# Second attention: the norms' shifts on the vector engine, and the scattered writes drawn together

## Chip, cores and metric

The kernel runs on one core of a Trainium2 chip. Its time is the device time of one execution in microseconds, the median of several; a profiled execution gives the trace.

## What is computed

Two transformer layers on x of 32 x 256 rows of 128 numbers, f32. T = 8192 rows in all.

```python
x = L0_attn_x
xn = _layernorm(x)
x = x + attention0(xn) + experts0(xn)    # 16 heads; top-1 of 8 experts, hidden 512
xn = _layernorm(x)
x = x + attention1(xn) + experts1(xn)    # banded, span 32, its output normed; top-2 of 8 and a shared expert
```

The second layer's attention multiplies scores by a band mask instead of a softmax, and norms its output rows with a weight and a bias:

```python
qkv = xn @ W_qkv + b_qkv
scores = einsum('bid,bjd->bij', q, k) / sqrt(C * 32)
scores = scores * band_mask(T=256, span=32)
out = einsum('bij,bjd->bid', scores, v)
return (out - mean) * rsqrt(var + 1e-5) * ln_w + ln_b
```

The second layer's experts take, for every row, the two largest of 8 gate logits; a shared expert (two products with a SiLU between) is added for all rows.

## The kernel before

The program is a row of blocks, each ended by a barrier of all engines: norms and projections of layer 0, its attention, the table stage, its experts, the second attention, the second experts, the final sum. The change is in the table stage and in the second attention.

Every engine runs its own instructions in order and waits on semaphores; the order in the code is the order on the engine. `row_statistics` makes the mean and variance of 512 rows (4 x 128) on DVE; GpSimd makes from them the factor rs = (var + eps) ** -0.5 and the shift -mean * rs; ScalarE then scales rows by both.

**Table stage.** From the counts of rows that each expert has, DVE makes the tables of blocks (`table_parts`, in three parts). GpSimd fills a tile with rows that mark padding (`pad_fill`), scatters one such tile behind each of the eight experts' rows (`pad_rows`: eight indirect DMAs, then a wait until they have landed), and makes the two masks of the second attention by five instructions on mdiag and mcross. DVE ends with an addition to b2x (L986), ScalarE loads small weights.

**Second attention.** 16 tiles of 512 rows (NT = 16, SUB = 4 groups of 128). A loop over 80 steps runs on each engine: step i is fifth p = i % 5 of tile k = i // 5 (SLICES = 5). Two things go on in a step. As long as i < 16, the rows of tile i are made ready: the sum of x, the first attention's projected output and the first experts' rows (`add_experts` on GpSimd, `project` on TensorE, `first_sum` on DVE, with the statistics), deviation (`deviation` on GpSimd), norm (`norm` on ScalarE, two tiles ahead), transpose, copy of the transpose, gate logits and their copy (`copy_logits`). pX is one buffer: TensorE's transpose of the next tile waits for the copy of the logits. In all 80 steps the attention and the shared expert of tile k go on, a fifth in each step:

- p = 0: queries, keys, values; DVE takes the statistics of the output of tile k-1 (`out_statistics`) and the values.
- p = 1, 2: first product of the shared expert; ScalarE's SiLU. At p = 1 GpSimd makes the deviation of the output of tile k-1 (`out_deviation`), at p = 2 ScalarE scales it, behind the SiLU (`norm_out`).
- p = 3: scores, masked on DVE (`mask`); half of the shared expert's second product.
- p = 4: the other half; the product of masked scores and values (`attend`), which waits for `norm_out` of tile k-1, since pO is one buffer; DVE finishes tile k-1 (`finish`) and adds the shared expert (`add_shared`).

Routing (largest two logits, ranks among the rows of one expert) is done for each half of the rows in steps 8 to 11 and 16 to 19 on DVE and TensorE, and at p = 3 and 4 of tiles 2 and 4 (ROUTE_AT); `count_hits` on TensorE uses pO and so waits for `norm_out` of the tile before. It gives every row its place in the experts' order.

The 128 scatters (`scatter`, L1693) write the normed rows to these places on GpSimd's queue: 64 groups of rows, once for each of the row's two experts, in two halves. At m = 32 and 96 the tag of every row is rewritten, and that waits until all scatters before have landed. The loop on GpSimd:

```python
if p == 1 and k >= 1:
    out_deviation(k - 1)
if i == NT - 4:
    pad_fill(pool)
if i >= 16:
    for m in range(2 * (i - 16), 2 * (i - 16) + 2):
        scatter(m)
```

So step 16 to step 79 issue two scatters each, ten from one `out_deviation` to the next. Behind the loop stand the last `out_deviation`, `pad_rows` with its wait, and the wait for the scatters; then the block ends, and the second experts load the rows.

Of the kernel before, what the change touches and what calls it, by code (L numbers as in the profile page):

```python
# [106 lines left out]
def layer_kernel(nc, x, Wq, bq, Wk, bk, Wv, bv, Wo, bo, gate0_w, gate0_b, w1_0, b1_0, w2_0, b2_0,  # L107
# [23 lines left out]
    with ctx:  # L131
# [6 lines left out]
        def sem(name):  # L138
            return ctx.enter_context(nc.semaphore(name))
# [299 lines left out]
        def blocks(pre, calls, free, start, xs, eb, bs, nb, room, ph):  # L439
# [27 lines left out]
            def pad_rows(pool):  # L467
                pool.wait_ge(r_pad, calls + 1)
                for e in range(E):
                    pool.indirect_dma_start(  # L470
                        out=xs, out_offset=bass.IndirectOffsetOnAxis(pad[:, e:e + 1], 0),
                        in_=fill[:, e, :], in_offset=None).then_inc(r_dma, 16)
                pool.wait_ge(r_dma, 16 * (E + 1) * (calls + 1))

            def table_parts(dve):
# [43 lines left out]
                    link(dve.tensor_tensor(ebf[:], ebf[:], past[:, :, E - 1], ALU.mult))  # L519
                    link(dve.tensor_tensor(bs[:], bsf[:], ebf[:], ALU.add))  # L520
                return block_counts, block_experts, block_starts
            return pad_fill, pad_rows, table_parts

# [420 lines left out]
        with ExitStack() as ph:  # L946
# [5 lines left out]

            block = ph.enter_context(nc.Block())

            pad_fill, pad_rows, table_parts = blocks("r0", 0, rows0, T, xs0_d, eb0, bs0, NB0, room, ph)

            @block.sync
            def _(sp):
# [29 lines left out]
            @block.gpsimd  # L988
            def _(pool):
                pad_fill(pool)  # L990
                pad_rows(pool)

                link = chain(pool, c_m, 0)
                link(pool.memset(mdiag[:], 1.0))
                link(pool.memset(mcross[:], 1.0))
                link(pool.affine_select(out=mdiag[:], in_=mdiag[:], compare_op=ALU.is_ge, fill=0.0, base=0,
                                        pattern=[[1, P]], channel_multiplier=-1))
                link(pool.affine_select(out=mdiag[:], in_=mdiag[:], compare_op=ALU.is_ge, fill=0.0,
                                        base=SPAN - 1, pattern=[[-1, P]], channel_multiplier=1))
                link(pool.affine_select(out=mcross[:], in_=mcross[:], compare_op=ALU.is_ge, fill=0.0,  # L1000
                                        base=SPAN - 1 - P, pattern=[[-1, P]], channel_multiplier=1))

# [207 lines left out]
        with ExitStack() as ph:  # L1212
# [50 lines left out]
            d_st = sem("d_sts")  # L1263
            d_agg = sem("d_agg")
            d_ve = sem("d_ve")
            d_rs = sem("d_rss")
            d_tag = sem("d_tag")
            d_xn = sem("d_xns")
# [29 lines left out]
            WS = 2 * E  # L1298
            LINKS = 3
            ROUTE_AT = (2, 4)  # L1300

            pad_fill, pad_rows, table_parts = blocks("r1", 1, rows1, TOPK * T, xs1_d, eb1, bs1, NB1, room, ph)

            block = ph.enter_context(nc.Block())

# [142 lines left out]
            def _(act):  # L1448
# [35 lines left out]
                for i in range(SLICES * NT):  # L1484
                    k, p = i // SLICES, i % SLICES
                    if i < NT:
                        copy_xT(i)
                    if p == 0:
                        if k >= 1:
                            act.wait_ge(d_s, 2 * k)  # L1490
                        for n in range(2):
                            act.wait_ge(d_qk, 2 * k + n + 1)
                            act.activation(qkT[:, n, :], pM[:, n, :], ACT.Identity,
                                           bias=bqk1[:, n:n + 1]).then_inc(d_qks, 1)
                    elif p < 3:
                        silu(k, 2 * p - 2)
                        silu(k, 2 * p - 1)
                        if p == 2 and k >= 1:
                            norm_out(k - 1)
                    if i + 2 < NT:  # L1500
                        norm(i + 2)
                    if i < NT:
                        copy_logits(i)
# [3 lines left out]
            def _(dve):  # L1507
                def first_sum(t):
                    q = t % 4
                    dve.wait_ge(d_wo, t + 1)  # L1510
                    dve.wait_ge(d_sum, t + 1)
                    dve.tensor_tensor(rows_of(t), pC[:], rows_of(t), ALU.add).then_inc(d_x1, 1)
                    dve.wait_ge(d_x1, t + 1)
                    if t >= 4:
                        dve.wait_ge(d_rs, t - 3)
                    row_statistics(dve, st[:, t % 2, :, :], mv[:, q, :, :], rows_of(t), d_st, t, settled)\
                        .then_inc(d_agg, 1)

                def take_values(k):
                    dve.wait_ge(d_v, k + 1)  # L1520
# [16 lines left out]
                def out_statistics(k):  # L1537
                    dve.wait_ge(d_o, k + 1)
                    if k >= 2:
                        dve.wait_ge(d_rs2, k - 1)  # L1540
                    row_statistics(dve, st2[:], mv2[:, k % 2, :, :], pO[:], d_st2, k, settled).then_inc(d_agg2, 1)

                def finish(k):
# [56 lines left out]
                tables = table_parts(dve)  # L1600
                for t in range(3):
                    first_sum(t)
                for i in range(SLICES * NT):
                    k, p = i // SLICES, i % SLICES
                    if i + 3 < NT:
                        first_sum(i + 3)
                    if p == 0:
                        if k >= 1:
                            out_statistics(k - 1)
                        take_values(k)  # L1610
                    elif p == 3:
                        mask(k)
                        if k in ROUTE_AT:
# [22 lines left out]
                    if i in (31, 36, 41):  # L1636
                        tables[(31, 36, 41).index(i)]()
                out_statistics(NT - 1)
                finish(NT - 1)

            @block.gpsimd
            def _(pool):
# [5 lines left out]
                def deviation(t):  # L1648
# [2 lines left out]
                    if t >= 4:  # L1651
                        pool.wait_ge(d_xn, t - 3)
                    pool.tensor_tensor(rs[:, q, :], mv[:, q, :, 1], eps[:], ALU.add).then_inc(d_ve, 1)
                    pool.wait_ge(d_ve, 3 * t + 1)
                    pool.tensor_tensor(rs[:, q, :], rs[:, q, :], mhalf[:], ALU.pow).then_inc(d_ve, 1)
                    pool.wait_ge(d_ve, 3 * t + 2)
                    pool.tensor_tensor(shift[:, q, :], mv[:, q, :, 0], rs[:, q, :], ALU.mult).then_inc(d_ve, 1)
                    pool.wait_ge(d_ve, 3 * t + 3)
                    pool.tensor_tensor(shift[:, q, :], zero[:], shift[:, q, :], ALU.subtract).then_inc(d_rs, 1)

                def out_deviation(k):
                    s = k % 2
# [1 line left out]
                    if k >= 2:  # L1664
                        pool.wait_ge(d_on, k - 1)
                    pool.tensor_tensor(rs2[:, s, :], mv2[:, s, :, 1], eps[:], ALU.add).then_inc(d_ve2, 1)
                    pool.wait_ge(d_ve2, 3 * k + 1)
                    pool.tensor_tensor(rs2[:, s, :], rs2[:, s, :], mhalf[:], ALU.pow).then_inc(d_ve2, 1)
                    pool.wait_ge(d_ve2, 3 * k + 2)
                    pool.tensor_tensor(shift2[:, s, :], mv2[:, s, :, 0], rs2[:, s, :], ALU.mult).then_inc(d_ve2, 1)  # L1670
                    pool.wait_ge(d_ve2, 3 * k + 3)
                    pool.tensor_tensor(shift2[:, s, :], zero[:], shift2[:, s, :], ALU.subtract).then_inc(d_rs2, 1)

                def tags(i, n0, n):

# [26 lines left out]
                for i in range(SLICES * NT):  # L1702
# [6 lines left out]
                        out_deviation(k - 1)  # L1709
                    if i == NT - 4:  # L1710
                        pad_fill(pool)
                    if i >= 16:
                        for m in range(2 * (i - 16), 2 * (i - 16) + 2):
                            scatter(m)
                out_deviation(NT - 1)
                pad_rows(pool)
                pool.wait_ge(d_sc, 16 * TOPK * NS)

        experts("x1", 1, xs1_d, y1_d, eb1, bs1, NB1, NB0)
# [123 lines left out]
```

## Time and profile before

| | us |
|---|---|
| median of 3 runs | 1690.1 (1683.86 to 1692.0) |
| profiled execution, its own time | 1683.17 |
| its span, first to last instruction | 1681.4 |
| TensorE busy in the span | 1416.9 |
| GpSimd (POOL) busy | 1063.9 |
| DVE busy | 1098.2 |
| ScalarE (ACT) busy | 924.6 |

The shares of busy time are means over stages that differ. The second attention lies between about 988 and 1354 us of the span. In the rows further down, a row of the timeline has the start in us, the duration in us, engine, line, operation, what it writes and reads, and in brackets the idle time of the engine ahead of it and who ended it. PE is TensorE, PEld its weight loads, POOL GpSimd, SP the engine that issues plain loads.

### The profile page before, as it was taken

Reading aid. Unit: us, or ns where it says so; the run is one execution under the profiler, and the core shown is the slowest. Engines: PE = TensorE matmul, PEld = TensorE weight load, DVE = VectorE, ACT = ScalarE, POOL = GpSimd, SP = SyncE. Lnnn points to the kernel's source line nnn. Section 1 sums busy time; section 2 is a strip of 40 time slices with the busy share of each in tenths; the row PEclk is TensorE's granted clock in tenths of the full one; section 3 lists DMA queues with packets and bytes.
Section 4 is the critical chain, followed back from the end, with each engine's and each line's share of the span. In section 5 each row is a group of like instructions: output and inputs, shape, how many; then the busy total and the mean of one; then the engine's idle time right before and its main releaser. Section 6 shows DMA issues by size and latency. Waiting matters only on the chain. (4 is left out here: it accounts for less than half of the span.)

```text
span 1681.4 us, 41351 instructions
## 1 busy us (share of the span) xinstructions
PE 1416.9 (84%) x14738; PEld 1089.8 (65%) x14739; DVE 1098.2 (65%) x1833; ACT 924.6 (55%) x1565; POOL 1063.9 (63%) x827
## 2 busy tenths in 40 slices
PE   7849999999999999997199958887978579999970
PEld 5535666666666666664199956765656479999970
DVE  5558999999999999995365634643724323333329
ACT  7718888888888888885044425522323234444430
POOL 7614888888888888889344435535776734444440
PEclk9959999999999999998599978988989889999995
DMA  7962333333333333310633334200111112222228
GB/s 228 304 188 63 82 86 89 88 86 87 87 87 83 83 85 83 84 28 16 187 89 100 89 110 156 65 29 32 40 41 39 43 57 66 67 65 66 63 57 295
DMA packets 113324, 155.15 MB, mean 92 GB/s; under 512 B 18080, under 2 KB 84896, under 8 KB 108576
## 3 DMA queue, kind: packets, MB, share of 16 engines
q1 hardware_dynamic: 88352, 115.03, 25.2%
q0 software_dynamic: 13600, 28.45, 5.2%
q10 hardware_dynamic: 11232, 9.73, 1.8%
q8 instruction: 96, 1.57, 0.4%
q14 instruction: 44, 0.36, 0.1%
HBM read 95.33 MB, written 57.82 MB: 91 GB/s over the span
## 5 line engine op out<-in xcount | busy, mean ns | idle before, releaser
L871 ACT ACTIVATE Ex<-pB 128x512 f32<-128x512 f32 x512 | 524.4, 1104 | 108.4 <-PE pB L682 105.1
L912 POOL TENSOR_TENSOR V<-Ex,R 128x4096 f32<-128x4096 f32 x64 | 479.9, 7498 | 76.1 <-DVE R L793 76.1
L771 DVE TENSOR_REDUCE mg<-pA 128x128 f32<-128x2048 f32 x128 | 289.5, 2261 | 14.7 <-PE pA L665 11.8
L787 DVE TENSOR_REDUCE Z<-Ex 128x64 f32<-128x2048 f32 x128 | 290.8, 2274 | 5.4 <-ACT Ex L871 5.2
L682 PEld LDWEIGHTS pB<-qk 72*128 72x128 bf16 x2048 | 157.9, 97 | 122.7 <-issue 1.6
L1066 POOL DMA_INDIRECT y_d<-x1yb,x1xb x136 | 130.6, 960 | 152.9 <-DVE x1yb L1181 81.3
L677 PE MATMUL pB<-mh,identb 128*128 128x512 bf16 x512 | 198.1, 387 | 14.7 <-ACT Ex L871 2.4
L682 PE MATMUL pB<-qk 72*128 72x128 bf16 x2048 | 199.0, 219 | 0.0
L677 PE MATMUL pB<-ml,identb 128*128 128x512 bf16 x512 | 194.3, 379 | 0.0
L692 PE MATMUL pO<-V,Vh 128*8 128x128 f32 x4096 | 161.1, 278 | 12.0 <-POOL V L912 12.0
L1693 POOL DMA_INDIRECT xs_d<-d_xn,d_idx x128 | 127.9, 1000 | 41.8 <-issue 40.1
L665 PE MATMUL pA<-qk 72*128 72x128 bf16 x2048 | 140.6, 223 | 10.9 <-DVE mg L771 10.9
L1089 PE MATMUL x1pU<-x1xT,x1w1s 128*128 128x128 f32 x1088 | 146.0, 277 | 0.7 <-ACT x1xT L1126 0.7
L1100 PE MATMUL x1pY<-w2T,x1hT 128*128 x1088 | 143.8, 275 | 0.0
L1181 DVE COPY x1yb<-x1pY 128x128 f32<-128x128 f32 x136 | 39.7, 292 | 159.2 <-issue 80.1
L665 PEld LDWEIGHTS pA<-qk 72*128 72x128 bf16 x2048 | 118.5, 100 | 37.7 <-issue 27.8
L1089 PEld LDWEIGHTS x1pU<-x1xT,x1w1s 128*128 128x128 f32 x1088 | 133.3, 193 | 1.9 <-ACT x1xT L1126 0.9
L1100 PEld LDWEIGHTS x1pY<-w2T,x1hT 128*128 128x128 f32 x1088 | 132.4, 192 | 0.3 <-issue 0.2
L1138 ACT ACTIVATE x1hT<-x1pU 128x512 f32<-128x512 f32 x136 | 81.4, 598 | 85.6 <-PE x1pU L1089 72.1
L1066 POOL DMA_INDIRECT y_d<-x0yb,x0xb x72 | 69.2, 961 | 88.4 <-issue 45.0
L692 PEld LDWEIGHTS pO<-V,Vh 128*8 128x8 f32 x4096 | 88.0, 90 | 39.9 <-POOL V L912 12.8
L677 PEld LDWEIGHTS pB<-mh,identb 128*128 128x128 bf16 x512 | 49.5, 97 | 70.7 <-ACT Ex L871 69.6
(250 smaller groups left out, 2295.9 us busy)
## 6 DMA issues: line engine op xcount, KB each, us to landing
qk<-qs_d SPq DMA_DIRECT2D x96, 192.0 KB
qk<-ks_d SPq DMA_DIRECT2D x96, 192.0 KB
x1xb<-xs_d SPq DMA_DIRECT2D x136, 64.5 KB
f_ye<-y_d SPq DMA_DIRECT2D x16, 512.0 KB, 4.3
qs_d<-parts SPq DMA_DIRECT2D x16, 384.0 KB, 3.0
ks_d<-parts SPq DMA_DIRECT2D x16, 384.0 KB, 3.1
x0xb<-xs_d SPq DMA_DIRECT2D x72, 64.5 KB
xn_d<-xn SPq DMA_DIRECT2D x16, 258.0 KB, 3.3
```

Of the source, the lines that this page charges most:

```text
L665: ins = nc.tensor.matmul(pA[:, c, :], qk[:, s, 1, kc * HT + tok:kc * HT + tok + P], qk[:, s, 0, qh * HT + tok:qh * HT + tok + P], start=Tr ...
L677: nc.tensor.matmul(pB[:, g % 2, :, :], identb[:], m[:, j, :].unsqueeze(1).broadcast_to([P, BG, P]), start=(i == 0), stop=False, skip_group ...
L682: ins = nc.tensor.matmul(pB[:, g % 2, c, :], qk[:, s, 1, kc * HT + tok:kc * HT + tok + P], qk[:, s, 0, qh * HT + tok:qh * HT + tok + P], s ...
L692: ins = nc.tensor.matmul(pO[32 * c:32 * c + DK, g, :], Vh[:, s, kc * B + BG * g + c, :], En[:, j % 2, BG * g + c, :], start=(kc == 0 and g ...
L771: dve.tensor_reduce(mg[:, :, g], pA[:].rearrange("p b q -> p q b"), AX.X, ALU.max).then_inc(b_red, 1)
L787: dve.tensor_reduce(Z[:, q], Ex[:, j, q, :], AX.X, ALU.add).then_inc(b_sum, 1)
L871: act.activation(Ex[:, j, :, BG * g:BG * (g + 1)].rearrange("p q b -> p b q"), pB[:, g % 2, :, :], ACT.Exp).then_inc(b_exp, 1)
L912: pool.tensor_tensor(En[:, j % 2, :, :].rearrange("p b q -> p q b"), Ex[:, j, :, :], R[:, j % 2, :].unsqueeze(2).broadcast_to([P, P, B]), ...
L1066: pool.indirect_dma_start(out=y, out_offset=bass.IndirectOffsetOnAxis(xb[:, q, D:DR].bitcast(U32), 0), in_=yb[:, q, :], in_offset=None).th ...
L1089: ins = nc.tensor.matmul(pU[q % 2][:, c // 2, c % 2 * P:(c % 2 + 1) * P], w1s[:, q % 4, c * P:(c + 1) * P], xT[:, q % 2, :], start=True, s ...
L1100: ins = nc.tensor.matmul(pY[q % 2][:].unsqueeze(1), hT[:, q % 2, c, :], w2L[:, bass.ds(e, 1), c, :], start=(c == 0), stop=(c == HC - 1))
L1693: pool.indirect_dma_start(out=xs1_d, out_offset=bass.IndirectOffsetOnAxis(idx[:, i, n:n + 1], 0), in_=xn[:, n, :], in_offset=None).then_in ...
```

## The change

1. `pad_rows` no longer waits; the wait is a function of its own, `pads_written`. In the table stage it is called behind the masks, in the second attention at the end.
2. For both norms of the second attention GpSimd makes the factor alone, by two instructions; DVE makes the shift by one instruction, `first_shift` and `out_shift`. DVE's reuse of the statistics' buffer now waits for the scaling on ScalarE.
3. `norm_out` runs at p = 3 instead of p = 2. `out_shift` runs on DVE at p = 2.
4. Three scatters a step from step 16 on (PER_STEP), until all 128 are issued, instead of two.
5. `pad_rows` of the second layer is called in step 62 (80 - PADS_AT).

```diff
@@ blocks
+            def pads_written(pool):
                 pool.wait_ge(r_dma, 16 * (E + 1) * (calls + 1))
@@ table stage, gpsimd, behind the masks
+                pads_written(pool)
@@ second attention
+            PER_STEP = 3
+            PADS_AT = 18
@@ scalar
-                        if p == 2 and k >= 1:
-                            norm_out(k - 1)
+                    elif p == 3 and k >= 1:
+                        norm_out(k - 1)
@@ vector
                     if t >= 4:
-                        dve.wait_ge(d_rs, t - 3)
+                        dve.wait_ge(d_xn, t - 3)
...
+                def first_shift(t):
+                    q = t % 4
+                    dve.wait_ge(d_pw, t + 1)
+                    dve.scalar_tensor_tensor(shift[:, q, :], mv[:, q, :, 0], -1.0, rs[:, q, :],
+                                             ALU.mult, ALU.mult).then_inc(d_rs, 1)
+
+                def out_shift(k):
+                    s = k % 2
+                    dve.wait_ge(d_pw2, k + 1)
+                    dve.scalar_tensor_tensor(shift2[:, s, :], mv2[:, s, :, 0], -1.0, rs2[:, s, :],
+                                             ALU.mult, ALU.mult).then_inc(d_rs2, 1)
...
                     if k >= 2:
-                        dve.wait_ge(d_rs2, k - 1)
+                        dve.wait_ge(d_on, k - 1)
...
                 for t in range(3):
                     first_sum(t)
+                    if t >= 1:
+                        first_shift(t - 1)
                 for i in range(SLICES * NT):
                     k, p = i // SLICES, i % SLICES
+                    if i + 2 < NT:
+                        first_shift(i + 2)
                     if i + 3 < NT:
                         first_sum(i + 3)
                     if p == 0:
                         if k >= 1:
                             out_statistics(k - 1)
                         take_values(k)
+                    elif p == 2 and k >= 1:
+                        out_shift(k - 1)
...
                 out_statistics(NT - 1)
+                out_shift(NT - 1)
                 finish(NT - 1)
@@ gpsimd, deviation (out_deviation alike)
-                    pool.wait_ge(d_ve, 3 * t + 1)
-                    pool.tensor_tensor(rs[:, q, :], rs[:, q, :], mhalf[:], ALU.pow).then_inc(d_ve, 1)
-                    pool.wait_ge(d_ve, 3 * t + 2)
-                    pool.tensor_tensor(shift[:, q, :], mv[:, q, :, 0], rs[:, q, :], ALU.mult).then_inc(d_ve, 1)
-                    pool.wait_ge(d_ve, 3 * t + 3)
-                    pool.tensor_tensor(shift[:, q, :], zero[:], shift[:, q, :], ALU.subtract).then_inc(d_rs, 1)
+                    pool.wait_ge(d_ve, t + 1)
+                    pool.tensor_tensor(rs[:, q, :], rs[:, q, :], mhalf[:], ALU.pow).then_inc(d_pw, 1)
@@ gpsimd, loop
-                    if i >= 16:
-                        for m in range(2 * (i - 16), 2 * (i - 16) + 2):
+                    if i >= NT:
+                        for m in range(PER_STEP * (i - NT), min(PER_STEP * (i - NT + 1), TOPK * NS)):
                             scatter(m)
+                    if i == SLICES * NT - PADS_AT:
+                        pad_rows(pool)
                 out_deviation(NT - 1)
-                pad_rows(pool)
+                pads_written(pool)
```

## Rows read from the trace of the kernel before

**Rows 1.** Windows: length, busy PE, PEld, DVE, ACT, POOL, clock, DMA, GB/s.

```profile
1113.50:1337.40 223.90, 182.06 (x1009) 133.76 (x1007) 98.92 (x272) 65.76 (x130) 151.20 (x182) 0.91 0.12 38
```

**Rows 2.** Lines of POOL, 1113.5 to 1353.9: busy, mean ns, idle before.

```profile
L1693 POOL DMA_INDIRECT xs_d<-d_xn,d_idx x128 | 127.9, 1000 | 41.8 <-issue 40.1 <-POOL d_xn L1676 1.6
...
L1666 POOL TENSOR_TENSOR d_rs<-d_mv,eps 128x4 f32<-128x4 f32 x14 | 3.6, 256 | 41.7 <-DVE d_mv L103 41.5
...
L1676 POOL IOTA d_xn<- 128x32 uint32 x2 | 0.5, 252 | 3.7 <-DMA xs_d<-d_xn,d_idx 3.7
```

**Rows 3.** Timeline of POOL: deviations of tiles 2, 4, 7, 10, 15.

```profile
1113.55 0.19 POOL L1666 TENSOR_TENSOR d_rs<-d_mv,eps 128x4 f32<-128x4 f32 x1 [17.55 <-DVE d_mv L103]
...
1158.09 0.20 POOL L1666 TENSOR_TENSOR d_rs<-d_mv,eps 128x4 f32<-128x4 f32 x1 [9.37 <-DVE d_mv L103]
...
1209.93 0.22 POOL L1666 TENSOR_TENSOR d_rs<-d_mv,eps 128x4 f32<-128x4 f32 x1
...
1211.35 0.20 POOL L1670 TENSOR_TENSOR d_shift<-d_mv,d_rs 128x4 f32<-128x4 f32 x1
...
1257.28 0.20 POOL L1666 TENSOR_TENSOR d_rs<-d_mv,eps 128x4 f32<-128x4 f32 x1 [3.56 <-DVE d_mv L103]
...
1337.43 0.21 POOL L1666 TENSOR_TENSOR d_rs<-d_mv,eps 128x4 f32<-128x4 f32 x1
```

**Rows 4.** Timeline of PE: projections of tiles 7, 8; an attention product.

```profile
1186.78 1.88 PE L1354 MATMUL d_pM<-w1T,wqkv 128*128 128x512 f32 x4
...
1199.28 1.88 PE L1354 MATMUL d_pM<-w2T,wqkv 128*128 128x512 f32 x4
...
1213.51 0.46 PE L1399 MATMUL d_pO<-d_v,d_sm 128*128 128x128 f32 x2 [1.09 <-ACT d_o L1478]
```

**Rows 5.** Timeline of DVE: the end of one tile's statistics, a nameless release.

```profile
1217.09 0.38 DVE L103 BATCH_NORM_AGGREGATE d_mv<-d_st 128x2 f32<-128x6 f32 x4
...
1255.17 0.69 DVE L1556 TENSOR_TENSOR x<-d_pV,x 128x512 f32<-128x512 f32 x1 [5.36 <-remote]
```

**Rows 6.** Timelines of POOL, DVE and SP: the end of the table stage.

```profile
831.00 0.29 POOL L1000 TENSOR_SCALAR_AFFINE_SELECT mcross<-mcross 128x128 f32<-128x128 f32 x1
...
829.19 1.23 DVE L986 TENSOR_TENSOR b2x<-b2x,bo_bc 128x1024 f32<-128x1024 f32 x1 [8.77 <-DMA b1c<-in_L_ffn_b_dram]
...
833.52 0.37 SPq L1053 DMA_DIRECT2D x0xb<-xs_d  x1
```

**Rows 7.** Timeline of DVE: an opening sum.

```profile
1009.98 0.69 DVE L1512 TENSOR_TENSOR x<-d_pC,x 128x512 f32<-128x512 f32 x1 [3.30 <-POOL x L1646]
```

**Rows 8.** Timeline of PE: transposes behind p = 2, tiles 0 to 2.

```profile
1036.86 0.63 PE L1339 MATMUL d_pX<-ident,d_xn 128*128 128x128 f32 x4 [0.60 <-ACT d_lg L1463]
...
1063.24 1.09 PE L1339 MATMUL d_pX<-ident,d_xn 128*128 128x128 f32 x4 [1.99 <-ACT d_lg L1463]
...
1094.20 1.08 PE L1339 MATMUL d_pX<-ident,d_xn 128*128 128x128 f32 x4 [4.32 <-ACT d_lg L1463]
```

**Rows 9.** Windows as in rows 1, behind the last two of rows 8.

```profile
1062.40:1069.20 6.80, 5.96 (x28) 5.99 (x29) 2.87 (x13) 2.84 (x8) 3.17 (x6) 0.50 0.36 117
1093.10:1103.40 10.30, 9.20 (x54) 8.99 (x54) 1.81 (x6) 3.10 (x9) 2.60 (x3) 0.50 0.18 53
```

**Rows 10.** Timeline of ACT: last SiLU of tile 2, norm of tile 14.

```profile
1089.13 0.60 ACT L1470 ACTIVATE d_hT<-d_pH 128x512 f32<-128x512 f32 x1 [0.26 <-PE d_pH L1368]
...
1092.34 1.66 ACT L1453 ACTIVATE d_xn<-x,d_shift,d_rs 128x128 f32<-128x128 f32 x4
```

**Rows 11.** Timeline of DVE: the same multiplication twice.

```profile
1077.30 1.08 DVE L1571 TENSOR_TENSOR b2x<-b2x,d_mark 128x256 f32<-128x256 f32 x1
...
1087.90 0.42 DVE L1571 TENSOR_TENSOR b2x<-b2x,d_mark 128x256 f32<-128x256 f32 x1
```

**Rows 12.** Timelines of DVE and SP: last sum, next stage's first load.

```profile
1342.35 0.69 DVE L1552 TENSOR_TENSOR x<-x,d_o 128x512 f32<-128x512 f32 x1
...
1353.88 45.21 SPq L1053 DMA_DIRECT2D x1xb<-xs_d  x26
```

More of the change, by code:

```diff
@@ L521, in table_parts @@
                 return block_counts, block_experts, block_starts
-            return pad_fill, pad_rows, table_parts
+            return pad_fill, pad_rows, pads_written, table_parts
         with ExitStack() as ph:
@@ L953, in layer_kernel @@
             block = ph.enter_context(nc.Block())
-            pad_fill, pad_rows, table_parts = blocks("r0", 0, rows0, T, xs0_d, eb0, bs0, NB0, room, ph)
+            pad_fill, pad_rows, pads_written, table_parts = blocks("r0", 0, rows0, T, xs0_d, eb0, bs0, NB0, room, ph)
             @block.sync
@@ L1265, in layer_kernel @@
             d_ve = sem("d_ve")
+            d_pw = sem("d_pw")
+            d_pw2 = sem("d_pw2")
             d_rs = sem("d_rss")
@@ L1300, in layer_kernel @@
             ROUTE_AT = (2, 4)
-            pad_fill, pad_rows, table_parts = blocks("r1", 1, rows1, TOPK * T, xs1_d, eb1, bs1, NB1, room, ph)
+            PER_STEP = 3
+            PADS_AT = 18
+            pad_fill, pad_rows, pads_written, table_parts = blocks("r1", 1, rows1, TOPK * T, xs1_d, eb1, bs1, NB1, room, ph)
             block = ph.enter_context(nc.Block())
@@ L1666, in out_deviation @@
                     pool.tensor_tensor(rs2[:, s, :], mv2[:, s, :, 1], eps[:], ALU.add).then_inc(d_ve2, 1)
[L1667 to L1672, printed above, removed]
+                    pool.wait_ge(d_ve2, k + 1)
+                    pool.tensor_tensor(rs2[:, s, :], rs2[:, s, :], mhalf[:], ALU.pow).then_inc(d_pw2, 1)
                 def tags(i, n0, n):
```

## Prediction

> **What bounds the kernel now.** I read the page first: a single core, whose stages have different limits, and a change that touches one of them (the second attention) and the wait that ends the table stage ahead of the first experts. The chain of waits on the page begins in the last stage and says nothing here, so I went to the windows of the second attention. Its last 13 tiles take 223.9 us, in which GpSimd is busy 151.2 and TensorE 182.1 [rows 1]; neither is full, so the order of their waits decides. By lines, GpSimd's time there is 128 scattered writes of 127.9 us with 40.1 us of issue between them, (127.9 + 40.1) / 128 = 1.31 us each, and waits of 41.5 us for the statistics of the second norm [rows 2]. GpSimd works in order: at the second fifth of tile k it computes the deviation of tile k-1, then ten scatters until the next one. I call the start of the deviation of tile k d(k). From d(2) = 1113.55 to d(10) = 1257.28 are 143.7 us, from there to d(15) = 1337.43 80.2 us, 16.0 a tile [rows 3]. Ten scatters and a deviation of four instructions are 13.1 + 2 = 15.1 us: about the pace of the last tiles. TensorE alone needs less: from one tile's first projection to the next, with no wait between, 1186.78 to 1199.28, 12.5 us [rows 4]. So GpSimd sets the pace where DVE or TensorE don't come late, and they do come late (a wait of 5.36 us on DVE, released by nothing that the profile names [rows 5]; 9.37 us on GpSimd for DVE [rows 3]). Ahead of the scatters, in tiles 0 to 2, TensorE sets the pace and waits only where ScalarE holds it up [rows 8].
>
> **The change part by part.**
>
> *The table stage.* GpSimd's five mask instructions now run while the pads land. Before, the last of them began at 831.00 and ended at 831.29, and the next stage's first load was issued at 833.52, 2.2 us later. DVE's last addition ends at 830.42 [rows 6]. The stage will end with DVE: -0.9 us. The bounds are 0, if its experts wait for weights anyway, and 0.9.
>
> *The shift on DVE.* GpSimd's third instruction of a deviation starts 1.42 us after the first [rows 3]; it and the fourth go, 0.20 us each; with their gaps a deviation is about 0.5 shorter. In the opening sums DVE waits 3.30 us for GpSimd's sum of the next tile, which stands behind the deviation [rows 7]; two of the three rounds gate TensorE: 2 x 0.5 = -1.0 us. On DVE a shift is a 128x4 instruction, between the 0.1 of one aggregate (four in 0.38) [rows 5] and the 0.69 of a 128x512 one [rows 12]; I take 0.2, the nearer row. It stands ahead of the next first sum, so it makes DVE wait for GpSimd's power, about 1.4 us behind the statistics. DVE waited for TensorE longer than that in tiles 0 and 1, which covers it; behind it stand the first sum and so TensorE's next output projection. Where routing fills DVE (steps 9 to 12) there is no cover: 4 x 0.2 = +0.8. In the second norm the shift is queued ahead of the mask of the same tile, for which TensorE waits. That costs nothing while the mask has to wait for ScalarE's norm beside it anyway: both need the same power.
>
> A DVE multiplication at 1077.30 took 1.08 us beside GpSimd's sum and its twin at 1087.90 0.42 [rows 11]. The Trainium skill, "SBUF — State Buffer", section "Who interferes with whom", speaks against this part: a DVE instruction with two SBUF inputs and a GpSimd instruction that reads SBUF lock each other out for the whole instruction. By it a shift beside a sum would cost about 0.9 instead of 0.2, the four of them +3.6 and not +0.8; the rows agree that such a lock occurs, and it is part of the third rival.
>
> *The second norm's scaling one fifth later.* In the third fifth of tiles 1 and 2 ScalarE has two SiLUs, this scaling, the next tile's norm and only then the copy of the logits that TensorE's transpose waits for. TensorE waits 1.99 us in tile 1, 4.32 in tile 2, and 0.60 in tile 0, where there is no scaling yet [rows 8]. After both long waits the granted clock is 0.50, for 6.8 and 10.3 us, 5.96 and 9.20 of them busy [rows 9]: the lower of its two levels (1.2 of 2.4 GHz), on which half the work is done, 3.0 and 4.6 us lost. One fifth later ScalarE waited for TensorE, so the scaling fits. Tile 1: the wait falls to 0.60, -1.4, and below it the clock stayed up in tile 0, -3.0. Tile 2: ScalarE's norm can start when the last SiLU ends, 1089.13 + 0.60 = 1089.73, instead of 1092.34 [rows 10]: -2.6. What is left of that wait, 1.7 us, is close to 1.99, so I count half of the clock's 4.6, -2.3. The count of the routing hits needs this scaling and now waits for it: +1.0. Sum -4.4 - 3.9 = -8.3. The bounds: -4.0 without the clock, -10.6 with all of it.
>
> The Trainium skill, "TensorE: Matmul & The Clock Gate", section "What's actually happening", has the throttled clock as the default and activity as what releases it; the two falls of rows 9 behind waits agree. By it, without a count for what remains, tile 2 would lose the clock again and this part be -6.0.
>
> *Three scatters a fifth.* 128 scatters now fill steps 16 to 58, 15 between two deviations instead of 10. From d(2) to d(10) are eight rounds: 120 scatters x 1.31 = 157.2; eight deviations of 1.42 and a gap, 11.6; two waits for landed scatters before the tags are rewritten, (3.7 + 1.6) / 2 = 2.65 each [rows 2], 5.3. The waits for DVE are mostly covered, since five more scatters are 6.5 us: of the longest, 9.37 at d(4) [rows 3], 2.9 remain. Sum 177.0 against 143.7: +33.3. A round is then 22.1 us, and TensorE's 12.5 with late releases or half clock stays under it.
>
> *The last tiles.* Behind d(10) eight scatters and the eight pads remain, 16 x 1.31 = 21 us over two tiles, and TensorE has the pace. From d(7) = 1209.93 to the attention product that it releases, at 1213.51, are 3.6 us [rows 3, 4]; without the two instructions and with DVE's shift 3.4. Four tiles of 12.5 are 50. From the product to the end of its statistics, 1217.09 + 0.38 - 1213.51 = 4.0 [rows 4, 5]. For a clock that is low after the long waits and for late releases while 16 writes last I add 4.5, between 0 and 4 x (16.0 - 12.5) = 14, the excess of before. So d(10) to d(15) takes 3.4 + 50 + 4.0 + 4.5 = 61.9 against 80.2: -18.3.
>
> *The end.* From d(15) = 1337.43 DVE's last sum ended at 1342.35 + 0.69 = 1343.04, 5.6 us; the pads then ran on, and the next stage's load was issued at 1353.88, 16.45 us after d(15) [rows 3, 12]. With the pads done, DVE's sum is the end: 5.6 - 0.5 + 0.2 = 5.3, and 2.2 to the load as in [rows 6]: 7.5, so -8.9.
>
> Sum: -0.9 - 1.0 + 0.8 - 8.3 + 33.3 - 18.3 - 8.9 = -3.3 us. The profiled execution took 1683.2 us (span 1681.4), so 1679.9; the median of the runs shown is 1690.1, 0.4% above that execution, and on it the same change gives 1687. A difference within 0.5%, 8.5 us, a measurement of this kernel can hardly tell from none.
>
> **The rivals.** *Denser scatters make releases later.* For: late releases like that of [rows 5] stand beside scatters, and from d(2) to d(4) [rows 3] the two tiles of before took 22.3 us each with ten a tile. Against: one of them carries half of the routing. If a round takes 24 us instead of 22.1, GpSimd no longer hides TensorE's chain: 8 x 1.9 = +15, in all +12, 1702. It decides from 23.6 us a round; under that the time stays within 0.5%.
>
> *With the scatters over, what they held up recovers.* No allowance in the last tiles (-4.5), the clock stays up in tile 2 (-2.3), nothing left of the 9.37 (-2.9): -13, 1677. For: tiles 0 to 2 show no nameless releases. Against: the first of the last tiles comes out of a long wait.
>
> *The shift on DVE takes back what ScalarE's freed place gives.* DVE's wait for the power, or the lock, before each first sum delays TensorE's next projection by some 0.6 us in 13 steps, +7.8: in all +4.5, 1695, no difference that can be told. Against: DVE's long waits for TensorE there.
>
> **How the numbers follow.** The forecast, a gain of the early tiles and of the end that the front-loaded scatters take back, has 0.48; denser scatters 0.18; recovery 0.22; the shift 0.12. The likeliest one's own range, with its bounds (-4.5 to +9.5 from the last tiles, -2.3 to +4.3 from the clock), is 1680 to 1700. To leave no more than 2 in 10 out the range goes to 1674 and 1702. Faster by over 0.5%: the recovery and the low end of the forecast, 0.25. Slower: denser scatters and the high end, 0.22. Within: 0.53.
>
> **What would show it.** The deviations of tiles 3 to 10 should stand about 22 us apart with no idle on GpSimd, and those from 11 on 12.5 to 14. TensorE's waits of 1.99 and 4.32 us should be gone or below 2, and the clock at 1.00 in tile 1. The first scatter should start some 9 us earlier, and the next stage's load 7 to 8 us after the last deviation. I am wrong if GpSimd waits for DVE in the scatter tiles, if the last tiles keep 16 us, or if DVE's waits before the first sums are for GpSimd.

## The result and the profile after

The changed kernel takes 1700.55 us (median; 1696.22 to 1702.06), the kernel before on the same chip 1683.86: ratio 1.0094, 95% interval 1.0065 to 1.0123. It is slower by 0.9%. The forecast was 3.3 us less. The time lies near the first rival's 1702 and within the range of 1674 to 1702, but partly by luck: both were counted from the 1690.1 us of three runs, and the rival's own difference was +12 where the medians of seven runs each differ by 16.7. The profiled execution took 1702.06 us, span 1700.3, 18.9 more than before.

Below, first the window of the kernel before from d(2) to d(10) and those of the changed kernel from d(2) to d(10) and from d(10) to d(15), columns as in rows 1; then GpSimd's deviations of tiles 2 to 5, 9, 10 and 13 to 15 from its timeline.

```profile
1113.50:1257.28 143.78, 116.82 (x642) 85.74 (x641) 69.81 (x188) 41.42 (x82) 94.70 (x114) 0.90 0.12 38
...
1105.60:1304.20 198.60, 135.25 (x689) 95.62 (x688) 72.29 (x196) 43.49 (x85) 131.12 (x139) 0.83 0.12 40
1304.20:1365.60 61.40, 54.74 (x316) 40.51 (x316) 29.41 (x89) 21.79 (x44) 22.10 (x26) 0.94 0.06 19
```

```profile
1105.60 0.19 POOL L1688 TENSOR_TENSOR d_rs<-d_mv,eps 128x4 f32<-128x4 f32 x1 [12.76 <-DVE d_mv L103]
...
1127.09 0.21 POOL L1688 TENSOR_TENSOR d_rs<-d_mv,eps 128x4 f32<-128x4 f32 x1
...
1161.67 0.19 POOL L1688 TENSOR_TENSOR d_rs<-d_mv,eps 128x4 f32<-128x4 f32 x1 [14.35 <-DVE d_mv L103]
...
1184.82 0.21 POOL L1688 TENSOR_TENSOR d_rs<-d_mv,eps 128x4 f32<-128x4 f32 x1
...
1280.63 0.21 POOL L1688 TENSOR_TENSOR d_rs<-d_mv,eps 128x4 f32<-128x4 f32 x1
...
1304.17 0.21 POOL L1688 TENSOR_TENSOR d_rs<-d_mv,eps 128x4 f32<-128x4 f32 x1
...
1340.72 0.20 POOL L1688 TENSOR_TENSOR d_rs<-d_mv,eps 128x4 f32<-128x4 f32 x1 [8.86 <-DVE d_mv L103]
...
1353.17 0.20 POOL L1688 TENSOR_TENSOR d_rs<-d_mv,eps 128x4 f32<-128x4 f32 x1 [11.17 <-DVE d_mv L103]
...
1365.62 0.20 POOL L1688 TENSOR_TENSOR d_rs<-d_mv,eps 128x4 f32<-128x4 f32 x1 [11.17 <-DVE d_mv L103]
```

Against [rows 3], from the second attention's first instruction (GpSimd's tags, 996.56 before, 998.87 after) d(2) comes 10.3 us earlier; the eight rounds from d(2) to d(10) take 198.6 for 143.7, +54.9; the five last tiles 61.45 for 80.15, -18.7; d(15) to the next stage's load (1371.84) 6.2 for 16.45 [rows 12], -10.2. With 2.3 by which the stage begins later and 0.9 elsewhere that is the 18.9. In the eight rounds TensorE is busy 68% of the time at a granted clock of 0.83, where before it was busy 81% at 0.90; GpSimd is busy 66% in both.

The waits of that stretch (us in total, times, longest) say for what:

```profile
ACT d_qkT L1500 <- remote: 53.5, 6, 20.3
...
POOL d_rs L1688 <- DVE d_mv L103: 35.8, 4, 14.3
...
DVE d_st L98 <- remote: 14.9, 4, 7.1
...
DVE d_v L1542 <- remote: 13.1, 3, 8.5
...
DVE d_total L1602 <- remote: 12.9, 1, 12.9
...
ACT d_hT L1477 <- remote: 11.1, 4, 5.1
```

"Remote" is a release that the profile can't name: at that time it shows no instruction just ended that could have made it. Every instruction that waits so reads what TensorE has written. (Of GpSimd's 35.8, 12.76 stand ahead of d(2).) One is followed in the timelines of PE, DVE and POOL: TensorE counts the routing hits, DVE copies the total, TensorE goes on with it; the last line but one is GpSimd's last scatter of a run of thirty with one deviation in it.

```profile
1135.16 1.15 PE L1416 MATMUL d_pO<-ones,b2x 128*32 128x1 f32 x16 [0.74 <-ACT d_o L1485]
...
1150.37 0.15 DVE L1602 COPY d_total<-d_pO 32x8 f32<-32x8 f32 x1 [12.86 <-remote]
...
1151.02 1.22 PE L1421 MATMUL d_pO<-b2x,below 128*128 128x256 f32 x2 [12.73 <-DVE d_prior L1603]
...
1146.37 0.96 POOL L1711 DMA_INDIRECT xs_d<-d_xn,d_idx  x1 [0.30 <-issue]
1161.67 0.19 POOL L1688 TENSOR_TENSOR d_rs<-d_mv,eps 128x4 f32<-128x4 f32 x1 [14.35 <-DVE d_mv L103]
```

TensorE is done at 1136.31; DVE sees it at 1150.37, 3 us after the scatters have stopped (1147.33). TensorE's chain of that tile is late by this, so the statistics are, and GpSimd, which has run out of scatters, waits 14.35 us.

### The profile page after: what moved, and what is told of

Its sections match the earlier page's. It is cut to its first block and busy times, and to the rows that moved or that the text cites. A ratio compares the mean times of both kernels' runs of the same rounds, so it can differ in the third digit from the quotient of the medians.

```text
span 1700.3 us, 41324 instructions
## 1 busy us (share of the span) xinstructions
PE 1422.1 (84%) x14738; PEld 1088.7 (64%) x14739; DVE 1111.5 (65%) x1865; ACT 923.5 (54%) x1565; POOL 1049.3 (62%) x763
## 5 line engine op out<-in xcount | busy, mean ns | idle before, releaser
L1184 DVE COPY x1yb<-x1pY 128x128 f32<-128x128 f32 x136 | 39.7, 292 | 162.8 <-issue 86.4
L667 PEld LDWEIGHTS pA<-qk 72*128 72x128 bf16 x2048 | 118.6, 100 | 37.7 <-issue 27.8
```

What stands on the lines that cost most here:

```text
L667: ins = nc.tensor.matmul(pA[:, c, :], qk[:, s, 1, kc * HT + tok:kc * HT + tok + P], qk[:, s, 0, qh * HT + tok:qh * HT + tok + P], start=Tr ...
```

## The experiments

Two theories. A: while GpSimd issues scatters densely, TensorE's releases reach DVE and ScalarE late; this change made them denser. B: DVE's shift, queued ahead of its mask, ties TensorE's tile to GpSimd's lateness. From e6 on A is divided: what counts is the length of the unbroken run, the length of the pause, or the mean distance of the scatters. A ratio is to the kernel before on the same chip (its medians lay between 1672 and 1684 us, so ratios are compared, not times). "Nameless" is the sum of all remote waits of the second attention: 96.1 us before, 132.8 after. It comes from one profiled execution of each kernel; how much it varies from one execution to the next was not measured. The distance is the shortest round without a wait, divided by its scatters: 14.60 / 10 = 1.46 us before, 20.79 / 15 = 1.39 after.

**e1, e2, e3, e4: scatters thinner, later, spaced, undivided.**

```diff
e1  PER_STEP 3 -> 2; pad_rows(pool) behind the loop as before
e2  -  if i >= NT: ... scatter(m)        (loop)
    +  for m in range(TOPK * NS): scatter(m)   (behind the loop)
e3     scatter(m)
    +  pool.tensor_tensor(spare[:], eps[:], mhalf[:], ALU.pow).then_inc(d_gap, 1)
    +  pool.wait_ge(d_gap, m + 1)
e4  -  out_deviation on gpsimd
    +  dve.tensor_scalar(rs2, var, EPS, None, ALU.add); dve.reciprocal(rs2, rs2)
```

In e4 DVE makes the second norm's factor as 1 / (var + eps), without the root.

> The changed kernel, but two scatters a fifth and the pads behind the loop, as before: the shifts on DVE, the later scaling and the moved wait alone. Theory A (releases): what TensorE releases reaches DVE and ScalarE late while GpSimd issues scatters back to back, and passes when GpSimd pauses; ten in a row instead of fifteen bring the waits of before back, the early tiles keep their 10 us: 10 to 14 us faster than before, ratio 0.992 to 0.994. Theory B (order): DVE's shift, queued ahead of the mask, carries GpSimd's lateness into TensorE's tile; then the scatter tiles stay slow and the ratio is 1.00 or more.

> The changed kernel with all 128 scatters behind the loop. Theory A: no wait that ends with a nameless release in tiles 3 to 15, and they follow each other every 12.5 to 13 us, d(2) to d(15) in 165 us instead of 260; the 128 scatters then cost 128 x 1.31 = 168 us behind the last deviation, in all some 1770 us. Theory B: the order is unchanged, the tiles stay at 16 us or more, d(2) to d(15) 210 us or more, in all 1815 us or more.

> The changed kernel with a small GpSimd power (128x4, 1.04 us, of constants, result unused) behind every scatter, so that 1.3 to 1.5 us lie between two scatters instead of 0.30. GpSimd then needs 15 x 2.5 + 1.4 = 39 us a tile. Theory A: the gaps let the releases through: nameless waits of DVE and ScalarE fall from some 38 and 65 us to under 10, GpSimd waits for DVE nowhere behind d(2), d(2) to d(10) 310 us, in all about 1810 us. Theory B, and any theory in which the rate of the scatters does not matter: the nameless waits stay as long.

> The changed kernel, with the factor of the second norm on DVE right behind its statistics, as an addition and a reciprocal in place of the power (so the second norm's factor is 1/(var+eps), not its root); GpSimd has scatters and pads alone and no pause but those for the tags. Theory A: with no pause the late releases grow to 10 us and more each, tiles in the scatter stretch take 20 us or more, no faster than the changed kernel by more than 10 us. Theory B, and the step of the prediction in which GpSimd's round of 22 us sets the pace: the tiles fall to 12.5 to 15 us, 40 us or more faster than the changed kernel.

e1: 1671.68 us, ratio 0.994 (0.9916 to 0.9964), nameless 104.8. Three a fifth with the pads within cost some 26 us by the two ratios (1.0094 and 0.994); what is left of the change is a gain.

e2: 1777.28 us in a single run, where A had some 1770 and B 1815 or more. From d(7) to d(15) a tile takes (1273.50 - 1171.02) / 8 = 12.8 us, and nameless waits are down to 3.8, a single one: with the scatters away TensorE's releases are prompt, with the shift where the change put it. That is against B.

e3: 1817.18 us in a single run; no remote wait is left in the stage, though there are as many scatters. From d(3) to d(12) GpSimd never waits for DVE; its own rounds of 37.4 to 39.7 us set the pace.

e4: 1766.34 us, ratio 1.0507 (1.0452 to 1.0562). GpSimd has less to do than in the changed kernel and the kernel is slower still, by some 70 us going by the ratios. The remote waits from 1105 to 1260:

```profile
DVE d_sm L1549 <- remote: 37.9, 2, 33.6
DVE d_st L98 <- remote: 33.5, 2, 23.2
...
ACT d_qkT L1500 <- remote: 32.5, 2, 28.3
...
DVE x L1579 <- remote: 25.0, 2, 17.6
```

In the whole stage 276.8 us, the longest 48.6: without the deviations' breaks scatters stand 1.27 us apart. GpSimd's round can't be what sets the pace here, for it has none; A holds.

**e5 and e8: parts of the change alone.**

```diff
e5  open kernel of before, with
    -  if i >= 16: for m in range(2 * (i - 16), 2 * (i - 16) + 2):
    +  if i >= NT: for m in range(3 * (i - NT), min(3 * (i - NT + 1), TOPK * NS)):
    +  if i == SLICES * NT - 18: pad_rows(pool)
    -  pad_rows(pool)  +  pads_written(pool)   (behind the loop)
e8  e1, with norm_out(k - 1) at p == 2 again
```

> The kernel before with three scattered writes a fifth and the pads within, and nothing else of the change: both shifts still on GpSimd, the second norm's scaling at two fifths. Theory A (late releases): what two a fifth won back on the changed kernel, 29 us, is lost here too, because it needs neither the shift on VectorE nor the scaling's place: about 1710 us (1700 to 1720), and the nameless waits of VectorE and ScalarE add up to over 110 us where they add up to 96 in the kernel before. Theory B (VectorE's shift, put ahead of its mask, ties TensorE's tile to GpSimd's lateness): without that shift the prediction's sums for the scatters and the pads hold, +33.3 - 18.3 - 8.9 = +6 us, 1690 us.

> Two scatters a fifth, pads behind the loop, shifts on VectorE, and the second norm's scaling put back behind the activations of the third fifth: the change without its third, fourth and fifth parts. The prediction gave the scaling's place 8.3 us on tiles 1 and 2 and the shifts about -1: if that holds, the statistics of tile 2 come 4 to 8 us later than in the run of two a fifth (1107.5 there), and the time is 1676 to 1680 us. Rival: the scaling's place is worth nothing, and the 12 us between the run of two a fifth and the kernel before come from the shorter steps on GpSimd (its round of 14.4 us instead of 14.9): 1672 us.

e5: 1705.32 us, ratio 1.0127 (1.0086 to 1.0167), nameless 118.6. The scatters and the pads lose all of the time by themselves, without the shift on DVE: B is out, and so is the prediction's +6.

e8: 1674.4 us, ratio 0.996 (0.994 to 0.9979); d(2) 110.4 us behind the stage's start, 110.9 in e1, 106.7 in the changed kernel, whose code is e1's up to there. The interval overlaps e1's: what the scaling's place is worth by itself is not told by the time.

**e6, e7, e9, e13, e14: pauses among two scatters a fifth.** All are e1 with instructions on GpSimd that only take time:

```diff
e6   + a 128x4 addition (0.25 us) and its wait behind every scatter
e7   + if m % 10 == 4: a 128x4 power (1.05 us) and its wait
e9   + if m % 10 == 4: a 128x4 addition and its wait
e13  + if m % 10 == 9: a 128x4 power and its wait   (right ahead of the deviation)
e14  + if m % 10 == 4: two additions, each with its wait
```

> Two scatters a fifth and the pads behind the loop, as in the run of two a fifth, with one short addition (some 0.2 us and its wait) on GpSimd behind each scatter: scatters stand some 1.57 us apart where they stand 1.27 apart in that run and 2.4 in the run with a power behind each. Ten take 15.7 us, a round with the deviation 17.2. Theory A with releases that pass in any gap somewhat longer than the bare 0.30 us: the nameless waits all but vanish, and thirteen rounds take 13 x 17.2 = 224 us where they took 219: about 1677 us. Theory A with releases that need a gap near 1 us: the nameless waits stay at 100 us or more and the rounds get longer by what was added, 13 x 3 = 39: about 1710 us. The prediction's step, that GpSimd's own round sets the pace: its round goes from 14.6 to 17.2, 13 x 2.6 = +34: about 1705 us, with no nameless waits to speak of on either side.

> Two scatters a fifth and the pads behind the loop, with one power (1.04 us and its wait, some 1.33 us) on GpSimd in the middle of each tile's ten scatters, so that the unbroken runs are five scatters long where they were ten. Theory A (the length of the unbroken run sets how long releases are held up): the longest nameless wait falls from 12 us to some 6, their sum of 105 us to about half, and a round comes to GpSimd's own 14.6 + 1.3 = 15.9: 13 x 15.9 = 207 us for 219, about 1660 us (1655 to 1668). The prediction's step (GpSimd's round sets the pace and its waits for VectorE are few): the pauses are only added, 13 x 1.33 = +17: about 1689 us.

> The run with a pause within ten, with a short addition (0.25 us and its wait) in the place of the power. Theory A as the two runs with gaps have shaped it (any break in the run of scatters lets the held releases through, and five scatters in a row hold nothing up): no nameless waits, and GpSimd's round falls from 15.4 to some 14.65 us, so thirteen rounds take 190 us for 200: 1650 us (1646 to 1655). Rival (a pause must have some length of the order of 1 us): the nameless waits come back to 50 us or more and the time lies at 1665 to 1672 us.

> Two a fifth, pads behind the loop, and the power of the run with a pause within ten moved from the middle of each tile's ten scatters to their end, right ahead of the deviation: the same work on GpSimd and the same mean distance of scatters, 1.54 us, but unbroken runs of ten and one pause of 2.8 us. Theory A by the length of the unbroken run: nameless waits of 60 to 110 us as in the run of two a fifth, and 1672 to 1685 us. Theory A by the mean distance: no nameless waits and 1660 us.

> Two a fifth, pads behind the loop, and two short additions one behind the other (0.25 us each and their waits, some 0.6 us more than bare) in the middle of each tile's ten scatters. If 0.6 us is enough of a pause: no nameless waits, rounds of 14.95 us where the power gave 15.4, and 1655 us (1651 to 1660). If it is too short: 40 to 90 us of nameless waits and 1660 to 1668 us.

e6: 1680.18 us, ratio 0.9982 (0.996 to 1.0005), no nameless waits: shortest rounds of 17.01 us against e1's 14.31, 0.27 more from scatter to scatter, are enough.

e7: 1659.57 us, ratio 0.9859 (0.9826 to 0.9892), no nameless waits, where about half had been expected to stay. GpSimd does 13 powers more than in e1, and the ratio is 0.8 points lower (0.9859 against 0.994). The step followed above in the changed kernel, in e7's timelines of PE, DVE and POOL, beside a pause:

```profile
1125.24 1.15 PE L1418 MATMUL d_pO<-ones,b2x 128*32 128x1 f32 x16 [0.74 <-issue]
...
1127.37 0.15 DVE L1604 COPY d_total<-d_pO 32x8 f32<-32x8 f32 x1 [2.22 <-PE d_pO L1418]
...
1127.79 1.09 POOL L1736 TENSOR_TENSOR d_spare<-eps,mhalf 128x4 f32<-128x4 f32 x1
1129.17 1.03 POOL L1713 DMA_INDIRECT xs_d<-d_xn,d_idx  x1 [0.29 <-POOL d_spare L1736]
...
1219.21 0.22 POOL L1690 TENSOR_TENSOR d_rs<-d_mv,eps 128x4 f32<-128x4 f32 x1
...
1234.58 0.21 POOL L1690 TENSOR_TENSOR d_rs<-d_mv,eps 128x4 f32<-128x4 f32 x1
```

DVE has its total 1.0 us behind the end of TensorE's matmuls (14.1 in the changed kernel) and the release has a name. The last two lines are a round of 15.37 us with no wait in it: now GpSimd's own round does set the pace, as the prediction had it.

e9: 1666.22 us, ratio 0.9908 (0.9891 to 0.9925), nameless 85.4. A's form "any break is enough" failed and its rival came: the same runs of five as in e7, with a shorter pause, hold releases up nearly as in e1.

e13: 1668.37 us, ratio 0.9977 (0.9962 to 0.9991), nameless 22.5: e7's distance, but runs of ten. That is far from the 60 to 110 that the length of the run would give, though not none, and the 1660 us of the mean distance didn't come either: with the same work on GpSimd it takes 213.8 us from d(2) to d(15), e7 209.1, e1 219.2. So neither form came out whole. e14: 1654.3 us, ratio 0.9884 (0.9864 to 0.9904), nameless 20.4, between e9 and e7.

**e10, e11, e12: the changed kernel with pauses.** Behind the fifth and tenth of a tile's fifteen scatters an addition (e10) or a power (e12), or an addition behind the eighth (e11):

```diff
e10  + if m % 15 in (4, 9): pool.tensor_tensor(spare[:], eps[:], mhalf[:], ALU.add) and its wait
e11  + if m % 15 == 7: the same
e12  + if m % 15 in (4, 9): the same with ALU.pow
```

> The changed kernel as it is, three scatters a fifth and pads within, with a short addition on GpSimd behind each tile's fifth and tenth scatter: unbroken runs of five. Theory A: no nameless waits, GpSimd's rounds go as the prediction's sum had them (15 scatters, deviation, two pauses: 21.4 us; eight rounds with the tags some 175 us where the prediction had 177.0 and the changed kernel took 198.6), the last tiles take 61.5 as they did: 1700.6 - 23 = about 1677 us (1672 to 1682). Rival (three a fifth are too much for TensorE's tile, whatever the releases): GpSimd still waits some 20 us for VectorE and the time stays at 1695 to 1702 us.

> The changed kernel with one short addition on GpSimd behind each tile's eighth scatter: unbroken runs of eight and seven. Theory A gives the bounds alone: where a run of eight holds nothing up, as a run of five does, 1674 us; where it holds up as a run of ten does, some 100 us of nameless waits and 1685 to 1695 us.

> The changed kernel with a power (1.04 us and its wait) behind each tile's fifth and tenth scatter. Theory A, with a pause that must be long enough: no nameless waits; GpSimd's round is its bare 20.5 plus two pauses of 1.0 that the run with one pause in ten showed, 22.6; eight rounds with two waits for tags take 187 us where the changed kernel took 198.6 and the prediction had 177.0; the last tiles stay at 61.5: about 1700.6 - 11 = 1689 us (1684 to 1693). Rival (three a fifth hold releases up with any pause): waits above 60 us and a time at or above 1692 us.

e10: 1691.75 us, ratio 1.0055 (1.0039 to 1.0071), nameless 117.9, where short pauses had been expected to leave none and to gain 23 us; the interval overlaps the changed kernel's. e11: 1690.49 us, 1.0068 (1.0045 to 1.009), 103.0, the second of its two cases. e12: 1696.43 us, ratio 1.0129 (1.0106 to 1.0151). None of the three is told apart from the changed kernel by its time. But e12's stretch from d(2) to d(10) is the test of the failed step; its window, and its waits of GpSimd there (the 17.0 stands ahead of d(2)):

```profile
1105.70:1298.90 193.20, 127.19 (x698) 96.42 (x697) 71.10 (x196) 45.27 (x86) 148.70 (x155) 0.81 0.13 41
```

```profile
POOL xs_d L1713 <- issue: 34.1, 102, 4.1
...
POOL d_rs L1690 <- DVE d_mv L103: 17.0, 1, 17.0
...
POOL d_xn L1696 <- DMA xs_d<-d_xn,d_idx: 3.0, 2, 1.5
```

No remote wait stands in that stretch (7.3 us in the whole stage), and no round waits for DVE. 193.2 less 16 pauses of 1.04 (what one added to the shortest round, 15.35 in e7 against 14.31 in e1) is 176.6, where the prediction had 177.0, 2.9 of it waits. The pauses cost nearly what the waits had, so the time doesn't show it; the expected 1689 us was missed.

The runs with scatters beside TensorE's work, in the order of the scatters' distance:

```
kernel    distance us   nameless us   longest run   ratio
e4        1.27          276.8         32            1.0507
after     1.39          132.8         15            1.0094
e5        1.39          118.6         15            1.0127
e11       1.41          103.0          8            1.0068
e10       1.43          117.9          5            1.0055
e8        1.43          106.5         10            0.996
e1        1.43          104.8         10            0.994
e9        1.45           85.4          5            0.9908
before    1.46           96.1         10            1
e14       1.47           20.4          5            0.9884
e12       1.51            7.3          5            1.0129
e13       1.53           22.5         10            0.9977
e7        1.54            0            5            0.9859
e6        1.70            0            1            0.9982
e3        2.50            0            1            one run
```

The nameless waits follow the mean distance more than the length of the run: runs of five stand at both ends. Between 1.45 and 1.54 us a scatter they go from some 90 us to none, but not in strict order (e13 has more than e12), and e13 beside e7 shows that the length of the run has a part of its own.

## Why the prediction was wrong

**The step that failed** is "three scatters a fifth", +33.3. Its terms for GpSimd's work held: 198.6 less the waits for DVE (14.35, 4.62 and 4.10, sum 23.1) is 175.5, where it had 177.0 - 2.9 = 174.1. Wrong was that "the waits for DVE are mostly covered", 2.9 left, and that TensorE's tile "with late releases" stays under a round of 22.1 us. That took the late releases as a fixed delay, which longer rounds cover; they grow with the density of what was to cover them. e12 shows the other side: with the releases prompt the step comes to its sum. GpSimd waiting for DVE in the scatter tiles was the prediction's own sign of being wrong. With +54.9 in the place of +33.3, all else as forecast, the total would have been +18.3; it was +18.9 in the profiled executions, +16.7 by the medians.

**The rival** "denser scatters make releases later" had the mechanism, and nearly the price: 24 us a round, measured 198.6 / 8 = 24.8. The sign for it was in the rows: of some 98 us of nameless waits in the kernel before, 96 lie in the stretch with scatters, and in [rows 5] DVE sees TensorE at 1255.17, 1.5 us after a run of scatters. The prediction saw this sign and gave the rival 0.18; it set against it that one of the slow tiles of before carries half of the routing, and its sum had no term by which releases grow with the density of the scatters.

**Early tiles** (-1.0 and -8.3, shifts and scaling): the sizes came out, in part by luck. d(0) came 1.2 us earlier from the stage's start, the step to d(1) is 28.1 us for 32.5 (-4.3, forecast -4.4), to d(2) 19.8 for 24.5 (-4.7, forecast -3.9). TensorE's waits of 1.99 and 4.32 us [rows 8] are 0.60 and 1.59, as forecast, and the granted clock is 1.00 where the kernel before has 0.86 and 0.80. Timeline of PE of the changed kernel; windows of the kernel before (first two) and of the changed kernel:

```profile
1063.47 0.63 PE L1346 MATMUL d_pX<-ident,d_xn 128*128 128x128 f32 x4 [0.60 <-ACT d_lg L1470]
...
1088.99 0.63 PE L1346 MATMUL d_pX<-ident,d_xn 128*128 128x128 f32 x4 [1.59 <-ACT d_lg L1470]
```

```profile
1055.00:1080.00 25.00, 22.41 (x151) 20.18 (x151) 13.77 (x45) 13.50 (x34) 13.79 (x24) 0.86 0.27 87
1080.00:1105.00 25.00, 19.27 (x119) 16.80 (x117) 11.73 (x46) 12.22 (x32) 10.71 (x21) 0.80 0.08 22
...
1055.00:1080.00 25.00, 23.81 (x178) 20.62 (x177) 19.82 (x72) 16.34 (x41) 13.64 (x17) 1.00 0.30 95
1080.00:1105.00 25.00, 20.95 (x151) 17.29 (x150) 15.88 (x54) 12.62 (x31) 7.42 (x11) 1.00 0.08 22
```

How much of it is the scaling's place is less sure. e5, which has the code of before up to there, and e8, with the scaling back, have the same waits (1.98 us in tile 1; 4.29 and 4.11 in tile 2) but took 29.6 and 29.5 us for the first step, with the clock at 1.00, and 24.6 and 25.0 for the second, with 0.72 and 0.80. So the clock that the prediction gave back in tile 1 (-3.0) had fallen in the one execution that it read and not in these two, and the place is worth 1.4 there. In tile 2 the executions with the scaling at its new place took 19.8 (the changed kernel and e9, the clock at 1.00) to 24.1 us (e1, 0.75), and in most of them the clock fell: the place gives 0.9 to 5.2, and the forecast's -2.3 for the clock came true in the one execution by which it is judged here. The prediction's bound of -4.0 without the clock also leaves out its own +1.0 for the count of the routing hits; with it the bound is -3.0.

**The shift on DVE**: the bare instruction is 0.16 us (forecast 0.2), but not everywhere. DVE's shifts and, last, GpSimd's sum beside one of them, from the timelines of the changed kernel:

```profile
1032.13 1.23 DVE L1529 SCALAR_TENSOR_TENSOR d_shift<-d_mv,d_rs 128x4 f32<-128x4 f32 x1 [1.41 <-POOL d_rs L1681]
...
1067.96 0.16 DVE L1529 SCALAR_TENSOR_TENSOR d_shift<-d_mv,d_rs 128x4 f32<-128x4 f32 x1
...
1032.07 1.27 POOL L1672 TENSOR_TENSOR x<-x,d_room 128x512 f32<-128x512 f32 x1
```

Seven of the first norm's sixteen shifts took 0.85 to 1.23 us, those that start beside such a sum. By the Trainium skill, "SBUF — State Buffer", section "Who interferes with whom", a DVE instruction with two SBUF inputs and a GpSimd instruction that reads SBUF lock each other out, and the trace agrees. The third rival, made partly of this, did not come for another reason: TensorE's projections waited no longer for DVE than before (7.5 us in four waits, 8.6 before), since DVE has time to spare ahead of them. DVE waits for the power 8 times there, 1.4 us at most, as forecast.

**The last tiles**: 61.45 us, forecast 61.9; the last two are 12.45 each. **The end**: 6.2 us, forecast 7.5. **The table stage**: the masks end long before the stage does, as said, but DVE's last addition waits for a load that lands between 829.1 and 833.1 us in these runs; no gain of 0.9 can be seen in that.

## What to carry to other kernels

Look where nameless waits stand in a trace, and what runs beside them: if they keep to a stretch in which GpSimd issues indirect DMAs back to back, the issue rate is part of the cost of every handover from TensorE. There, spreading the issues or putting in a pause (here 1 us in every ten scatters, ratio 0.9859, and 0.9884 with 0.4 us, the two best versions of this study, not told apart) can gain more than the issuing engine loses. When work that disturbs others is moved closer together, price the disturbance by its density and don't let the same work count as the cover of the delay that it makes.

## What the runs showed of the hardware

A scatter of 128 rows holds GpSimd for 1.0 us with 0.3 to the next. With scatters 1.27 to 1.46 us apart, DVE and ScalarE waited up to 48.6 us at a stretch for releases of TensorE that the trace can't name; at 1.54 and more there is no such wait. It is not the bytes: the queues moved 41 GB/s in e7 from d(2) to d(15), without such waits, and 40 in the changed kernel from d(2) to d(10) with them. TensorE's waits for DVE and ScalarE carry names throughout.

The Trainium skill, "Perfetto Trace Analysis", section "Summary: the profiler window per engine type", says of TensorE that the end shown is estimated and that neither the true end nor the way of its release to the other engines is in the profile. So by that page the delay can lie in the matmuls' end or in the release. The wait of 20.3 us in the changed kernel points to the release; timelines of PE, DVE, ACT and, last, POOL:

```profile
1192.85 3.62 PE L1361 MATMUL d_pM<-w1T,wqkv 128*128 128x512 f32 x4
1201.07 2.08 PE L1368 MATMUL d_pV<-wqkv,w1T 128*128 128x128 f32 x8 [4.60 <-DVE x L1575]
1202.94 2.53 PE L1375 MATMUL d_pH<-w1T 128*128 128x512 f32 x4
...
1208.14 0.89 DVE L98 BATCH_NORM_STATS2 d_st<-d_pO 128x6 f32<-128x128 f32 x4 [7.13 <-remote]
...
1208.24 1.26 ACT L1500 ACTIVATE d_qkT<-d_pM,bqk 128x512 f32<-128x512 f32 x2 [20.30 <-remote]
...
1204.42 0.96 POOL L1711 DMA_INDIRECT xs_d<-d_xn,d_idx  x1 [0.30 <-issue]
```

ScalarE waits for the first of these products, which by the profile ends at 1196.47. It starts only at 1208.24, though TensorE, which works in order, began its next products at 1201.07 and 1202.94. DVE, which waits for a product older still, starts 0.1 us ahead of ScalarE, and both start some 3 us behind the end of the last scatter of a run (1205.38). So here the product was done and its release was held up. What holds the releases up stays open. Nor does any run tell why e13 keeps 22.5 us at a distance at which e7 has none.
